# DMA row counts of 80, 128 and 32 and a second issuing engine for the loads of a recommendation kernel on eight cores

## Chip, cores and metric

The kernel runs on the 8 cores of one Trainium2 chip as one program; each core works on its own 256 of the 2048 batch rows, and no core waits for another. The metric is the device time in microseconds of the slowest core, lower is better.

## What is computed

Each batch row has 39 ids, each of which picks a row of 16 numbers from its own table (1000 to 125000 rows long). The 39 x 16 embedding goes through two layers of products of features (a compressed interaction network), the results are summed over the 16 components, joined with 16 dense features, and put through a three-layer perceptron.

```
e  = stack(tbl_f[ids[:, f]])                      # 2048 x 39 x 16
z0 = einsum('bid,bjd->bdij', e, e)                # all pairs of features
cur0 = relu(z0 @ W0)                              # 128 maps: 64 go on, 64 are output
z1 = einsum('bid,bjd->bdij', e, cur0[:, :64])
cur1 = relu(z1 @ W1)                              # 128 maps
z  = sum over the 16 components of [cur0[:, 64:], cur1]
y  = relu(relu([z, dense] @ W_top1 + b_top1) @ W_top2 + b_top2) @ W_top3
```

## The kernel before, in words

A core's 256 batch rows are two tiles of 128. The kernel has a start-up part and then a pipeline.

**Start-up.** SyncE's queue (SP) loads the ids, then the selection matrix of the lookups (`in_sel_hi`, 25 partitions), then the 24 small tables in six groups, "quads" 0 to 5 (line 291, semaphores `small_in[q]`). A quad of tables with 1000 rows is stored as slabs of 125 partitions (quads 0 and 1, four slabs of 512 bytes a partition each, in tile `aa`), a quad with 1250 rows as eight slabs of 79 partitions (quads 2 to 5, 4096 bytes a partition, in tile `vv`). Behind them, on the same queue, come eight more loads (lines 292 to 299): the two halves of W0 (`in_w0a`, `in_w0b`, 117 partitions), the 0/1 matrix `in_sel_x`, W1, the dense features, the last layer's weights and two biases.

For tile 0 the 24 small tables are looked up without a gather: `make_diffs(q)` (line 712) puts id minus row number into PSUM, an engine turns it into a one-hot matrix (VectorE by an equality, line 507; ScalarE by a square and a relu, lines 447 and 449, for the second half of quads 2 to 5), `look_up(q)` (line 731) multiplies it with the quad's slabs, and `pick(q)` on VectorE (lines 519 and 523) keeps the right one of 8 neighbours. TensorE's order is diffs 0, diffs 1, then for each q: diffs q+2, lookup q. `look_up(q)` waits for `small_in[q]` and for the one-hots of quad q. VectorE's order is one-hots 0 and 1, then for each q: one-hots q+2, pick q; after pick 1 it waits for both halves of W0 and adds them (line 652), and the one-hots of quad 4 and pick 2 stand behind that wait. ScalarE's order is its four one-hots, then W0 and W1 rounded (lines 455, 457; they wait for the addition and for W1), then the embedding split into three bf16 parts (`split_high`, line 368, which waits for all six picks).

GpSimd (POOL) meanwhile gathers the other ids, 15 for tile 0 and 39 for tile 1, each by one indirect DMA (line 335), 54 in all. Its other work, the subtraction of line 345, stands behind the last gather.

**Pipeline.** Eight chunks (2 tiles x 4 quarters of the 16 components) go through layer 0 and layer 1, cut into units. For a unit, TensorE spreads the embedding over partitions (line 770), VectorE multiplies (line 573), ScalarE and GpSimd split the product into a rounded part and a rest (lines 412 and 345) except in the first units, and TensorE contracts it with the weights (line 799). Between the layers SP copies layer 0's output into the tile `vv` (line 306) and shifted rows of `aa` (line 313), by DMA. The first two chunks' layer 0 and the first chunk's layer 1 use no split, so GpSimd's first subtraction belongs to the third chunk.

Of the kernel before, what the change touches and what calls it, by code (L numbers as in the profile page):

```python
# [24 lines left out]
L, H = 128, 64  # L25
DENSE = 16
M1, M2 = 512, 256
TILE = 128
TILES = B // TILE
DQ = 4  # L30
CHUNK = DQ * TILE
# [5 lines left out]

R0, B0, V0 = 3, 2, 4
ROWS0 = R0 * F
PAIRS0 = [(b, v) for b in range(B0) for v in range(V0) if R0 * (V0 * b + v) < (F + 1) // 2]  # L40
ROWSA = ROWS0 + R0 * (V0 - 1)
N0 = len(PAIRS0)

# [64 lines left out]
SLABS = [(n, s * -(-k // -(-k // 128)), -(-k // -(-k // 128))) for n, k in enumerate(BLOCKS) for s in range(-(-k // 128))]  # L108
NS = len(SLABS)

SEL_AT = [sum(k for _, _, k in SLABS[:s]) for s in range(NS + 1)]

QUAD = 512 // (LO * D)
# [37 lines left out]
def build(nc, ids, ids_small, tables, small, sel_x, sel_hi, lo_steps, w0a, w0b, w1, dense_t, wts, wt3, b1, b2, out):  # L151
# [3 lines left out]
    with ctx:  # L155
# [2 lines left out]


        selx = sb("selx", [128, sel_x.shape[1]], bf16)  # L160
        w0 = sb("w0", [ROWS0, N0, L], f32)
        w1s = sb("w1s", [128, T1, V1, L], f32)
        w0h, w0l = sb("w0h", [ROWS0, N0, L], f32r), sb("w0l", [ROWS0, N0, L], f32r)
        w1h, w1l = sb("w1h", [128, T1, V1, L], f32r), sb("w1l", [128, T1, V1, L], f32r)
# [18 lines left out]
        lo_mask = sb("lo_mask", [128, max(LOOKED * LO, M2)], f32)  # L183


        aa = sb("aa", [ROWSA, V0, CHUNK], f32)
        vv = sb("vv", [128, 2, V1, CHUNK], f32)
        zz = sb("zz", [128, ZRING, ZV, CHUNK], f32)
        ph, pl = sb("ph", [128, PRING, PV, CHUNK], f32r), sb("pl", [128, PRING, PV, CHUNK], f32r)
# [14 lines left out]


        flat = lambda x: x[:, :, :, :].rearrange("p r v c -> p (r v c)")
        w0t = flat(zz)[0:ROWS0, 0:N0 * L].rearrange("p (n l) -> p n l", l=L)
        onehot = flat(zz)[:, N0 * L:N0 * L + len(ONEHOTS) * CHUNK].rearrange("p (g x) -> p g x", x=CHUNK)
        small_aa = aa[:, 0:QUAD, :].rearrange("p v (n x) -> p (v n) x", x=LO * D)
        small_vv = vv[:, :, :, :].rearrange("p k v (n x) -> p (k v n) x", x=LO * D)  # L210
        in_aa = QUAD_SLABS[2][0]
        small_s = lambda s, n=1: small_aa[:, s:s + n, :] if s < in_aa else small_vv[:, s - in_aa:s - in_aa + n, :]
        selh = wt[0:LOOKED + 1, 0:-(-SEL_AT[-1] // 2)].bitcast(bf16)
        picked = [sum1, s0h]

        ps = lambda name: ctx.enter_context(nc.psum_tensor(name, [128, 512], f32))
# [64 lines left out]
        with nc.Block() as block:  # L281

            @block.sync
            def _(sp):
                sp.dma_start(ids_s[:, :, :], ids.rearrange("(t p) f -> p t f", p=TILE)).then_inc(ids_in, 16)
                sp.dma_start(ids_t[:, :], ids_small).then_inc(ids_t_in, 16)
                sp.dma_start(selh[:, 0:SEL_AT[-1]], sel_hi).then_inc(look_in, 16)
                sp.dma_start(lo_at[:, :], lo_steps).then_inc(look_in, 16)
                for q, slabs in enumerate(QUAD_SLABS):
                    k, a, b = SLABS[slabs[0]][2], slabs[0], slabs[-1] + 1  # L290
                    sp.dma_start(small_s(a, b - a)[0:k, :, :], small[0:k, a:b, :]).then_inc(small_in[q], 16)
                sp.dma_start(w0[:, :, :], w0a).then_inc(w0_in, 16)
                sp.dma_start(w0t, w0b).then_inc(w0_in, 16)
                sp.dma_start(selx[:, :], sel_x).then_inc(selx_in, 16)
                sp.dma_start(w1s[:, :, :, :], w1).then_inc(w1_in, 16)
                sp.dma_start(feat0[H:H + DENSE, :], dense_t).then_inc(mlp_in, 16)
                sp.dma_start(wt3_s[:, :], wt3).then_inc(mlp_in, 16)
                sp.dma_start(b1_s[:, :], b1).then_inc(mlp_in, 16)
                sp.dma_start(b2_s[:, :], b2).then_inc(mlp_in, 16)

                def lay_h(c):

                    sp.wait_ge(h_made, c + 1)
                    for v in range(V1):
                        rows = s0h[H + J1 * v:H + J1 * (v + 1), :].unsqueeze(1).to_broadcast([J1, A1, CHUNK])
                        sp.dma_start(vv[:, c % 2, v, :], rows).then_inc(h_laid, 16)  # L306

                def lay_aa(c):

                    sp.wait_ge(copies_taken, 2 * c + 2)  # L310
                    for v in range(V0 - 1):
                        at = R0 * (V0 - 1 - v)
                        sp.dma_start(aa[0:ROWS0, v, :], aa[at:at + ROWS0, V0 - 1, :]).then_inc(aa_laid, 16)

                lay_h(0)
                for c in range(1, CHUNKS):
                    if c + 1 < CHUNKS:
                        lay_aa(c + 1)
                    lay_h(c)
                    if c == 1:  # L320

                        for by_act in range(2):
                            sp.wait_ge(diffs_made[by_act], sum(g[2] == by_act for g in ONEHOTS))
                        sp.dma_start(wt[:, :], wts).then_inc(mlp_in, 16)
                for t in range(TILES):

                    sp.wait_ge(y_taken, t + 1)
                    sp.dma_start(out[:, t * TILE:(t + 1) * TILE], ys[:, t * TILE:(t + 1) * TILE]).then_inc(out_sent, 16)
                sp.wait_ge(out_sent, 16 * TILES)
# [26 lines left out]
            def _(act):  # L356
# [23 lines left out]
                def take_a(c):  # L380
                    act.wait_ge(copies_made, 2 * c + 2)
                    if c:

                        act.wait_ge(zz_made, LAST_B[c - 1] + 1)
                        if count(LAST_B[c - 1] + 1, "d"):
                            act.wait_ge(d_made, count(LAST_B[c - 1] + 1, "d"))
                    nc.scalar.activation(aa[:, V0 - 1, :], copied_a[0:ROWSA, :], ACT.Copy).then_inc(copies_taken, 1)

                def take_shift(c):

# [51 lines left out]
                def make_onehot(g):  # L442
# [5 lines left out]
                    act.wait_ge(squares_made, n + 1)  # L448
                    nc.scalar.activation(onehot[0:k, g, :], onehot[0:k, g, :], ACT.Relu, bias=1.0, scale=-1.0).then_inc(onehots_made[1], 1)

                for g, x in enumerate(ONEHOTS):
                    if x[2]:
                        make_onehot(g)
                act.wait_ge(w0_added, 1)
                nc.scalar.activation(w0h[:, :, :], w0[:, :, :], ACT.Copy).then_inc(w0_high, 1)
                act.wait_ge(w1_in, 16)
                nc.scalar.activation(w1h[:, :, :, :], w1s[:, :, :, :], ACT.Copy).then_inc(w1_high, 1)
                split_high(0)
# [41 lines left out]
            def _(dve):  # L500
# [145 lines left out]
                for q in range(QUADS):  # L646
                    if q + 2 < QUADS:
                        make_onehots(q + 2)
                    pick(q)
                    if q == 1:  # L650
                        dve.wait_ge(w0_in, 32)
                        nc.vector.tensor_tensor(w0[:, :, :], w0[:, :, :], w0t, ALU.add).then_inc(w0_added, 1)
                split_rest(0)
                split_rest(1)
                split_last(0)
# [2 lines left out]
                for u in range(U):  # L658
                    if u == FIRST_B[1]:
                        take_shifts(1)  # L660
                    if u == B0 + 1:
                        add_up0(0)
                    if u == W0_AT:
                        dve.wait_ge(w0_high, 1)
                        nc.vector.tensor_tensor(w0l[:, :, :], w0[:, :, :], w0h[:, :, :].bitcast(f32), ALU.subtract).then_inc(w0_split, 1)
                    if u == W1_AT:
                        dve.wait_ge(w1_high, 1)
                        nc.vector.tensor_tensor(w1l[:, :, :, :], w1s[:, :, :, :], w1h[:, :, :, :].bitcast(f32),
                                                ALU.subtract).then_inc(w1_split, 1)
                    product(u)  # L670
                    if u and u - 1 != LAST_B[0]:
                        rest_d(u - 1)
                    product_d(u)
                    if u == LAST_B[0]:
                        rest_d(u)
                    for c in range(1, CHUNKS):
                        if u == LAST_B[c] + AHEAD:
                            add_up0(c)
                    for c in range(CHUNKS - 1):
                        if u == LAST_O[c] + 1 + AHEAD:  # L680
                            add_up1(c)
                    if u == LAST_B[Q - 1] + 1 + AHEAD:
                        fold(0, sum0, feat0, H, sums0_made, 1, feat0_made)
                    if u == LAST_O[Q - 1] + 2 + AHEAD:
                        fold(0, sum1, feat1, L, sums1_made, 2, feat1_made)
                    if u == LAST_B[CHUNKS - 1] + 1 + AHEAD:
                        fold(1, sum0, feat0, H, sums0_made, 3, feat0_made)
                    if u == SLOT[Q - 3] + SPLIT_AT + 1 + AHEAD:
                        split_rest(2)
                    if u == SLOT[Q - 3] + SPLIT_AT + 3 + AHEAD:  # L690
                        split_last(2)
# [9 lines left out]
            def _(pe):  # L701
                def make_diffs(q):

                    for g, (quad, slabs, by_act) in enumerate(ONEHOTS):
# [4 lines left out]

                            (pe.wait_ge(squares_made, n - 1) if by_act else pe.wait_ge(onehots_made[0], n - 1))  # L710
                        for m, s in enumerate(slabs):
                            last = nc.tensor.matmul(diff_bank(by_act, n)[0:k, m * TILE:(m + 1) * TILE], selh[:, SEL_AT[s]:SEL_AT[s] + k],  # L712
                                                    hi_one[:, :], start=True, stop=True)
                        last.then_inc(diffs_made[by_act], 1)

# [213 lines left out]

def _indices():  # L930

    w0a = np.full((ROWS0, N0), -1)
    w0b = np.full((ROWS0, N0), -1)
    for p, (b, v) in enumerate(PAIRS0):
        for m in range(ROWS0):
            r, i = divmod(m, F)
# [38 lines left out]

def _block_selections():

    x = np.zeros((LOOKED + 1, SEL_AT[-1]), np.float32)
    for s, (n, block, k) in enumerate(SLABS):
        x[n, SEL_AT[s]:SEL_AT[s] + k] = 1  # L980
        x[LOOKED, SEL_AT[s]:SEL_AT[s] + k] = -(block + np.arange(k))
# [56 lines left out]
```

## Time and profile before

| | us |
|---|---|
| median of 3 timed runs | 323.87 (322.65 to 324.68) |
| span of the slowest core in the profiled execution | 318.4 (core 7) |
| spans of all cores in it | 304.4 to 318.4 |

The span is counted from the first to the last instruction of the kernel. For the profiled execution the page gives the span and no other total; the three timed runs lie 4.2 to 6.3 us above the slowest core's span and 12.4 to 14.5 us above that of core 1, the slowest of cores 0 to 3. The page is that of core 7; rows of other cores are from the same execution. In the rows, PE is TensorE's matmul, PEld its weight load, DVE VectorE, ACT ScalarE, POOL GpSimd, SPq SyncE's queue. Text in square brackets is the engine's idle time before the instruction and what ended it.

### The profile page before, as it was taken

How to read it: one execution, taken by the hardware profiler on the slowest of the kernel's cores; microseconds unless marked ns; L12 is line 12 of the kernel's file. 1: busy time of each engine (PE TensorE's matmuls, PEld its weight loads, DVE VectorE, ACT ScalarE, POOL GpSimd, SP SyncE). 2: the span in 40 equal slices, each digit the busy share in tenths (PEclk: the TensorE clock that was granted, in tenths of full speed). 3: DMA queues.
4: the chain of work that ended last, by engine and by line, in shares of the span. 5: the costliest groups of instructions: out<-in, count | busy, mean ns of one | idle time of the engine just before them, and what ended most of it. 6: DMA issues, size and time to landing. Idle time of an engine off the chain costs nothing.

```text
span 318.4 us, 2585 instructions; the slowest of 8 cores (304.4 to 318.4 us)
## 1 busy us (share of the span) xinstructions
PE 231.5 (73%) x912; PEld 153.1 (48%) x912; DVE 202.9 (64%) x193; ACT 117.9 (37%) x137; POOL 192.1 (60%) x105
## 2 busy tenths in 40 slices
PE   4911011101895993999992999899899799996996
PEld 2711110100772441445771667576566477674775
DVE  3100100000855976999588998977999978999803
ACT  1010000100617211045667545755625755727401
POOL 5777777740000000049877796997959995987920
PEclk9999999999997998999998799999999999999999
DMA  3211117310000061850540081080180081250000
GB/s 61 61 32 32 33 39 224 114 25 0 2 0 0 0 108 27 190 164 0 146 80 0 4 196 22 30 183 11 45 176 4 15 192 19 28 104 0 2 0 0
DMA packets 10910, 18.85 MB, mean 59 GB/s; under 512 B 2581, under 2 KB 3487, under 8 KB 10642
## 3 DMA queue, kind: packets, MB, share of 16 engines
q1 hardware_dynamic: 9170, 18.25, 24.3%
q0 software_dynamic: 1728, 0.45, 1.6%
q8 instruction: 7, 0.11, 0.1%
q14 instruction: 5, 0.04, 0.0%
HBM read 5.99 MB, written 0.00 MB: 19 GB/s over the span
## 4 chain that ended last, share of the span: by engine, by line
PE 40%; issue 27%; DVE 18%; ACT 6%; DMA 5%; SPq 3%; DVEq 0%; ACTq 0%
PE cur L799 28%; DVE zz L573 11%; PE spread L731 4%; DMA vv<-s0h 4%; DVE spread L581 2%; PE spread L770 2%; SPq L306 2%; ACT parts L368 2%; ACT parts L373 2%; DMA lo_at<-in_lo_steps 1%; DVE half L617 1%; PE cur L712 1%; DVE parts L537 1%; PE copied_a L752 1%; DVE dl L587 1%
## 5 line engine op out<-in xcount | busy, mean ns | idle before, releaser
L345 POOL TENSOR_TENSOR pl<-zz,ph 128x1536 fp32r<-128x1536 f32 (+3 forms) x47 | 140.8, 3026 | 95.1 <-ACT ph L412 95.1
L412 ACT ACTIVATE ph<-zz 128x1536 fp32r<-128x1536 f32 (+3 forms) x47 | 61.1, 1300 | 71.2 <-DVE zz L573 65.6
L573 DVE TENSOR_TENSOR zz<-spread,vv 128x1536 f32<-128x1536 f32 (+1 forms) x40 | 75.2, 1884 | 8.6 <-DMA vv<-s0h 7.3
L335 POOL DMA_INDIRECT emb<-in_tbl,ids_s x54 | 51.1, 947 | 16.7 <-issue 14.3
L731 PE MATMUL spread<-vv,zz 79*128 79x128 f32 x64 | 16.6, 415 | 39.4 <-issue 39.4
L799 PE MATMUL cur<-ph,w1h 128*128 128x512 f32 x103 | 42.8, 416 | 0.4 <-POOL pl L345 0.4
L799 PE MATMUL cur<-ph,w1l 128*128 128x512 f32 x103 | 40.7, 395 | 0.0
L799 PE MATMUL cur<-pl,w1h 128*128 128x512 f32 x103 | 40.6, 394 | 0.0
L731 PEld LDWEIGHTS spread<-vv,zz 79*128 79x128 f32 x64 | 14.8, 322 | 39.7 <-issue 39.6
L799 PE MATMUL cur<-zz,w 117*128 117x512 f32 x68 | 33.8, 626 | 0.0
L573 DVE TENSOR_TENSOR zz<-spread,aa 117x1536 f32<-117x1536 f32 (+2 forms) x16 | 29.0, 1816 | 5.5 <-PE spread L770 5.3
L799 PE MATMUL cur<-zz,w1s 128*128 128x512 f32 x54 | 26.4, 616 | 0.0
L587 DVE TENSOR_TENSOR dl<-spread,dh 128x512 fp32r<-128x512 f32 (+1 forms) x36 | 24.4, 679 | 1.8 <-ACT dh L419 1.6
L770 PE MATMUL spread<-xs,selx 128*128 128x512 bf16 (+1 forms) x56 | 21.6, 398 | 5.3 <-DVE zz L573 4.9
L799 PEld LDWEIGHTS cur<-ph,w1h 128*128 128x128 f32 x103 | 19.3, 188 | 6.5 <-issue 1.2
L799 PEld LDWEIGHTS cur<-ph,w1l 128*128 128x128 f32 x103 | 19.3, 188 | 5.6 <-issue 1.2
L419 ACT ACTIVATE dh<-spread 128x512 fp32r<-128x512 f32 (+1 forms) x36 | 21.1, 586 | 1.7 <-DVE spread L581 1.1
L519 DVE TENSOR_TENSOR s0h<-spread,lo_mask 128x512 f32<-128x512 f32 x3 | 2.1, 694 | 30.8 <-remote 29.2
L799 PEld LDWEIGHTS cur<-pl,w1h 128*128 128x128 f32 x103 | 19.3, 187 | 4.7
L581 DVE TENSOR_TENSOR spread<-spread,vv 128x512 f32<-128x512 f32 x30 | 20.7, 689 | 0.2
L519 DVE TENSOR_TENSOR sum<-spread,lo_mask 128x512 f32<-128x512 f32 x3 | 2.1, 692 | 26.3 <-remote 25.6
L799 PEld LDWEIGHTS cur<-zz,w 117*128 117x128 f32 x68 | 12.9, 199 | 10.6 <-issue 9.7
(103 smaller groups left out, 288.7 us busy)
## 6 DMA issues: line engine op xcount, KB each, us to landing
vv<-s0h SPq DMA_DIRECT2D x32, 256.0 KB, 5.8
aa<-aa SPq DMA_DIRECT2D x18, 234.0 KB
w1s<-in_w SPq DMA_DIRECT2D x1, 1280.0 KB
vv<-in_small SPq DMA_DIRECT2D x4, 316.0 KB
wt<-in_wts SPq DMA_DIRECT2D x1, 1024.0 KB
emb<-in_tbl,ids_s POOLq DMA_INDIRECT x54
aa<-in_small SPq DMA_DIRECT2D x2, 250.0 KB
w<-in_w0a SPq DMA_DIRECT2D x1, 409.5 KB
```

The lines of the kernel that those rows point to most:

```text
L306: sp.dma_start(vv[:, c % 2, v, :], rows).then_inc(h_laid, 16)
L335: nc.gpsimd.indirect_dma_start(emb[:, t, f, :], None, tables[f], bass.IndirectOffsetOnAxis(ap=ids_s[:, t, f:f + 1], axis=0),).then_inc(row ...
L345: nc.gpsimd.tensor_tensor(pl[0:rows, p, 0:n, :], zz[0:rows, u % ZRING, 0:n, :], ph[0:rows, p, 0:n, :].bitcast(f32), ALU.subtract).then_inc ...
L368: nc.scalar.activation(part(0, a, b), by_field(emb[:, t, :, :], a, b), ACT.Copy).then_inc(high_split, 1)
L412: nc.scalar.activation(ph[0:rows, p, 0:n, :], zz[0:rows, u % ZRING, 0:n, :], ACT.Copy).then_inc(high_p, 1)
L419: nc.scalar.activation(dh[0:rows, d % DRING, :], spread[u % AHEAD][0:rows, :], ACT.Copy).then_inc(high_d, 1)
L573: nc.vector.tensor_tensor(zz[0:rows, u % ZRING, 0:n, :], one, other, ALU.mult).then_inc(zz_made, 1)
L581: nc.vector.tensor_tensor(bank, bank, other_of(u, whole(u)), ALU.mult).then_inc(d_made, 1)
L587: nc.vector.tensor_tensor(dl[0:rows, d % DRING, :], spread[u % AHEAD][0:rows, :], dh[0:rows, d % DRING, :].bitcast(f32), ALU.subtract).the ...
L731: last = nc.tensor.matmul(spread[q % AHEAD][:, at:at + LO * D], onehot[0:k, g, m * TILE:(m + 1) * TILE], small_s(s)[0:k, 0, :], start=bloc ...
L770: nc.tensor.matmul(spread[u % AHEAD][0:rows, :], selx[:, at:at + rows], xs[:, c % Q, :], start=True, stop=True).then_inc(spreads_made, 1)
L799: last = nc.tensor.matmul(acc[:, :], w[0:rows, :], x[0:rows, :], start=first and n == 0, stop=final and n == len(terms) - 1)
```

## The change

Tiles and transfers get more partitions: the slabs of quads 0 and 1 are loaded with 128 instead of 125, those of quads 2 to 5 with 80 instead of 79, both halves of W0 with 128 instead of 117, and the selection matrix with 32 instead of 25. What computes still uses the old row counts. The eight loads that stood last on SP's start-up list are issued by ScalarE, ahead of its first one-hot; SP's list ends with the six quads.

```diff
+ROWSW = 128
+SEL_ROWS = 32
-        w0 = sb("w0", [ROWS0, N0, L], f32)
+        w0 = sb("w0", [ROWSW, N0, L], f32)
-        aa = sb("aa", [ROWSA, V0, CHUNK], f32)
+        aa = sb("aa", [128, V0, CHUNK], f32)
-        w0t = flat(zz)[0:ROWS0, 0:N0 * L].rearrange("p (n l) -> p n l", l=L)
+        w0t = flat(zz)[0:ROWSW, 0:N0 * L].rearrange("p (n l) -> p n l", l=L)
-        selh = wt[0:LOOKED + 1, 0:-(-SEL_AT[-1] // 2)].bitcast(bf16)
+        selh = wt[0:SEL_ROWS, 0:-(-SEL_AT[-1] // 2)].bitcast(bf16)
@@ SyncE
-                    sp.dma_start(small_s(a, b - a)[0:k, :, :], small[0:k, a:b, :]).then_inc(small_in[q], 16)
-                sp.dma_start(w0[:, :, :], w0a).then_inc(w0_in, 16)
-                sp.dma_start(w0t, w0b).then_inc(w0_in, 16)
-                sp.dma_start(selx[:, :], sel_x).then_inc(selx_in, 16)
-                sp.dma_start(w1s[:, :, :, :], w1).then_inc(w1_in, 16)
-                sp.dma_start(feat0[H:H + DENSE, :], dense_t).then_inc(mlp_in, 16)
-                sp.dma_start(wt3_s[:, :], wt3).then_inc(mlp_in, 16)
-                sp.dma_start(b1_s[:, :], b1).then_inc(mlp_in, 16)
-                sp.dma_start(b2_s[:, :], b2).then_inc(mlp_in, 16)
+                    rows = 16 * -(-k // 16)
+                    sp.dma_start(small_s(a, b - a)[0:rows, :, :], small[0:rows, a:b, :]).then_inc(small_in[q], 16)
@@ ScalarE, ahead of the loop over ONEHOTS
+                act.dma_start(w0[:, :, :], w0a).then_inc(w0_in, 16)
+                act.dma_start(w0t, w0b).then_inc(w0_in, 16)
+                act.dma_start(selx[:, :], sel_x).then_inc(selx_in, 16)
+                act.dma_start(w1s[:, :, :, :], w1).then_inc(w1_in, 16)
+                act.dma_start(feat0[H:H + DENSE, :], dense_t).then_inc(mlp_in, 16)
+                act.dma_start(wt3_s[:, :], wt3).then_inc(mlp_in, 16)
+                act.dma_start(b1_s[:, :], b1).then_inc(mlp_in, 16)
+                act.dma_start(b2_s[:, :], b2).then_inc(mlp_in, 16)
@@ host arrays
-    w0a = np.full((ROWS0, N0), -1)
-    w0b = np.full((ROWS0, N0), -1)
+    w0a = np.full((ROWSW, N0), -1)
+    w0b = np.full((ROWSW, N0), -1)
-    x = np.zeros((LOOKED + 1, SEL_AT[-1]), np.float32)
+    x = np.zeros((SEL_ROWS, SEL_AT[-1]), np.float32)
```

The lines left out of this diff cut the wider tiles back to their old rows where an engine reads or writes them.

## Rows read from the trace of the kernel before

**Rows 1.** Spans and granted TensorE clock of the cores

```profile
core 0: 308.8 us, clock 0.889
core 1: 310.2 us, clock 0.890
core 2: 304.4 us, clock 0.966
core 3: 305.0 us, clock 0.966
core 4: 313.7 us, clock 0.978
...
core 7: 318.4 us, clock 0.979
```

**Rows 2.** Timeline of core 0, start-up, TensorE, SP queue and VectorE

```profile
3.23 30.55 SPq L291 DMA_DIRECT2D vv<-in_small  x4
...
15.97 0.63 PE L712 MATMUL copied_x<-hi_one,wt 25*79 25x128 bf16 x4
...
22.99 3.78 PE L731 MATMUL spread<-vv,zz 79*128 79x128 f32 x16 [6.40 <-DMA vv<-in_small]
...
27.15 0.63 PE L712 MATMUL copied_a<-hi_one,wt 25*79 25x128 bf16 x4
...
33.82 12.56 SPq L292 DMA_DIRECT2D w<-in_w0a  x1
35.65 3.78 PE L731 MATMUL spread<-vv,zz 79*128 79x128 f32 x16 [7.87 <-DMA vv<-in_small]
...
55.28 3.04 SPq L299 DMA_DIRECT2D b_s<-in_b  x1
65.15 1.09 DVE L652 TENSOR_TENSOR w<-w,zz 117x896 f32<-117x896 f32 x1 [47.78 <-DMA zz<-in_w0b]
...
66.94 7.17 PE L731 MATMUL spread<-vv,zz 79*128 79x128 f32 x32 [27.50 <-issue]
...
75.96 3.07 ACT L368 ACTIVATE parts<-emb 128x160 bf16<-128x160 f32 x2 [4.56 <-DVE emb L523]
```

**Rows 3.** Stretches of core 0, engines' busy time, then clock, DMA share, GB/s

```profile
7.00:8.00 1.00, 1.00 (x9) 0.70 (x8) 0.63 (x3) 0.00 (x0) 0.82 (x1) 1.00 0.59 134
...
20.00:30.00 10.00, 4.78 (x24) 4.33 (x24) 0.00 (x0) 1.22 (x2) 7.56 (x9) 1.00 0.12 32
...
56.00:57.00 1.00, 0.00 (x0) 0.00 (x0) 0.00 (x0) 0.00 (x0) 0.69 (x2) 1.00 0.89 311
```

**Rows 4.** Timeline of core 0, ScalarE's first square and GpSimd's first subtraction

```profile
10.62 0.59 ACT L447 ACTIVATE zz<-copied_x 79x512 f32<-79x512 f32 x1 [8.60 <-PE copied_x L712]
...
118.37 1.27 POOL L345 TENSOR_TENSOR pl<-zz,ph 117x512 fp32r<-117x512 f32 x1 [47.56 <-ACT ph L412]
```

**Rows 5.** Pipeline as one stretch, of core 0 and then of core 2

```profile
86.00:310.00 224.00, 210.49 (x742) 140.44 (x749) 177.78 (x161) 100.90 (x119) 140.00 (x47) 0.85 0.28 62
...
86.00:305.00 219.00, 195.85 (x749) 127.83 (x747) 181.16 (x162) 100.69 (x119) 140.71 (x47) 0.95 0.29 63
```

**Rows 6.** Timeline of core 7, start-up

```profile
23.35 0.80 PE L731 MATMUL spread<-vv,zz 79*128 79x128 f32 x2 [4.63 <-issue]
...
28.37 0.37 PE L731 MATMUL spread<-vv,zz 79*128 79x128 f32 x1 [2.54 <-issue]
...
31.28 0.37 PE L731 MATMUL spread<-vv,zz 79*128 79x128 f32 x1 [2.54 <-issue]
...
61.87 0.59 ACT L447 ACTIVATE zz<-copied_a 79x512 f32<-79x512 f32 x1 [43.18 <-remote]
...
81.52 10.61 PE L731 MATMUL spread<-vv,zz 79*128 79x128 f32 x48 [0.42 <-issue]
...
93.99 3.06 ACT L368 ACTIVATE parts<-emb 128x160 bf16<-128x160 f32 x2 [6.91 <-issue]
```

**Rows 7.** The gathers of line 335 on core 7: ns, then first and last start

```profile
L335 POOL DMA_INDIRECT emb<-in_tbl,ids_s x54: 940/944/1091, 2.8 to 67.3; - x54
```

More of the change, by code:

```diff
@@ L386, in take_a @@
                             act.wait_ge(d_made, count(LAST_B[c - 1] + 1, "d"))
-                    nc.scalar.activation(aa[:, V0 - 1, :], copied_a[0:ROWSA, :], ACT.Copy).then_inc(copies_taken, 1)
+                    nc.scalar.activation(aa[0:ROWSA, V0 - 1, :], copied_a[0:ROWSA, :], ACT.Copy).then_inc(copies_taken, 1)
                 def take_shift(c):
@@ L454, in _ @@
                 act.wait_ge(w0_added, 1)
-                nc.scalar.activation(w0h[:, :, :], w0[:, :, :], ACT.Copy).then_inc(w0_high, 1)
+                nc.scalar.activation(w0h[:, :, :], w0[0:ROWS0, :, :], ACT.Copy).then_inc(w0_high, 1)
                 act.wait_ge(w1_in, 16)
@@ L651, in _ @@
                         dve.wait_ge(w0_in, 32)
-                        nc.vector.tensor_tensor(w0[:, :, :], w0[:, :, :], w0t, ALU.add).then_inc(w0_added, 1)
+                        nc.vector.tensor_tensor(w0[0:ROWS0, :, :], w0[0:ROWS0, :, :], w0t[0:ROWS0, :, :], ALU.add).then_inc(w0_added, 1)
                 split_rest(0)
@@ L664, in _ @@
                         dve.wait_ge(w0_high, 1)
-                        nc.vector.tensor_tensor(w0l[:, :, :], w0[:, :, :], w0h[:, :, :].bitcast(f32), ALU.subtract).then_inc(w0_split, 1)
+                        nc.vector.tensor_tensor(w0l[:, :, :], w0[0:ROWS0, :, :], w0h[:, :, :].bitcast(f32), ALU.subtract).then_inc(w0_split, 1)
                     if u == W1_AT:
@@ L711, in make_diffs @@
                         for m, s in enumerate(slabs):
-                            last = nc.tensor.matmul(diff_bank(by_act, n)[0:k, m * TILE:(m + 1) * TILE], selh[:, SEL_AT[s]:SEL_AT[s] + k],
+                            last = nc.tensor.matmul(diff_bank(by_act, n)[0:k, m * TILE:(m + 1) * TILE], selh[0:LOOKED + 1, SEL_AT[s]:SEL_AT[s] + k],
                                                     hi_one[:, :], start=True, stop=True)
```

## The prediction

> **What bounds the kernel now.** I read the spans of the cores first. Cores 4 to 7 take longer than cores 0 to 3 at a higher clock [rows 1], so the page's core is not simply the one with the slowest TensorE, and I read a core of each kind.
>
> On core 0 the start-up is a wait for data. TensorE looks up quad 2 at 22.99, quad 3 at 35.65, each after an idle stretch that ends with the landing of `vv` [rows 2]. The spacing is 12.66 us for 79 x 4096 bytes = 324 KB, so 26 GB/s; the stretch from 20 to 30 us moves 32 GB/s in all, the gathers and other packets included, while the 125-row loads moved 134 and the 128-row load of W1 311 [rows 3]. Four such quads end near 23 + 3 x 12.7 = 61 us. The W0 halves stand behind them on the same queue: W0's first issue is held for 12.56 us, and VectorE, whose one-hots of quad 4 stand behind the addition, waits 47.8 us, until 65.15. Then two quads are looked up in 7.17 us and the embedding is split at 75.96 [rows 2]. From there the pipeline runs with TensorE busy 210 of 224 us [rows 5]. So about half of the first 76 us is a transfer problem, and the rest of the span is TensorE.
>
> Core 7 differs: quad 2 starts at 23.35, but the matmuls then come one per 2.9 us (28.37, 31.28) although each takes 0.37 and no transfer is named; ScalarE sat idle 43.18 us before a square; at 81.52 the last 48 go in 10.61 us, and the split follows at 93.99, 18.0 us after core 0's [rows 6]. GpSimd's gathers run through it without any delay, 54 in 2.8 to 67.3 [rows 7]. Whether this slowness belongs to the kernel or to the recording of it, no row decides, and it matters more than anything else below. If it is in the timed runs, they are core 7's 318.4 plus 5.5; if not, they are core 1's 310.2 plus 13.7 [rows 1]. I take the second, because the four cores 0 to 3, with the same program and the same gathers, show none of it.
>
> The Trainium skill, page "Runtime: NRT & Kernel Launch", section "The ~15µs preamble/postamble breakdown", puts 9 to 15 us around a kernel. By that rule 13.7 fits and 5.5 does not; no run here shows it.
>
> **The change part by part**, on core 0's clock.
>
> *Wider transfers.* The rates of rows 3 don't go by bytes: rows of 4096 bytes, the longest of the three small-table forms, move slowest. They go by the number of rows: 79 gives 32 GB/s, 125 gives 134, 128 gives 311. No row shows 80. Its bounds are the 79-row rate and the 128-row rate; I take the latter, since 79 is a prime, 125 has only fives in it, and 80 and 128 share the factor 16, which also is the number of DMA engines the page counts.
>
> The Trainium skill, page "DMA: Bandwidth & Descriptors", section "Why a DMA increments its semaphore by 16 and not by 1", says that a transfer runs on the largest number of engines, up to 16, that divides the row counts of both sides. By that rule 79 rows have 1 engine, 125 and 25 have 5, 117 have 13, and 80, 128 and 32 have 16. The trace agrees for 79, 125 and 128 (32, 134 and 311 GB/s).
>
> With it the start-up loads are, in KB: SP 39 + 12 + 226 + 4 + 2 x 256 + 4 x 320 = 2073, ScalarE 2 x 448 + 282 + 1280 + 20 = 2478. If both queues share alike at 300 GB/s from 3 us on, quad 2 (1113 KB of SP's and as much of the other) lands at about 10.6 us and everything at 18.5. TensorE is free for quad 2 when diffs 4 end, at 15.97 + 0.63 = 16.60 [rows 2]. So the transfers are hidden. At half that rate quad 2 lands at 18.2 and quad 5 at 34: it costs 3 to 4 us, the upper bound.
>
> *The eight issues on ScalarE.* On SP the seven after the first took from 33.82 + 12.56 = 46.4 to 55.28 + 3.04 = 58.3, so 11.9 us [rows 2]; the first, without a full queue, I price like its neighbours of 0.3 to 0.5. From 0.75 they end near 13, and with a table load of 1.3 us the first square comes near 14.5 instead of 10.62 [rows 4]. TensorE needs that square for the second part of diffs 4 (15.97) and the second activation for lookup 2 at 16.6; with 0.6 + 0.6 us behind 14.5 it is just in time. The issues will be longer where both queues drain at once; bounds are 0 and, with the full-queue hold of 12.56 us added, about 11 (first square near 27). I take 2.0, near the low end, because the hold came from the 26 GB/s transfers ahead in the queue, and these are not in ScalarE's. What SP issues later (lines 306, 313) has long been waiting for data, so the shorter list gives nothing there. ScalarE's roundings of W0 and W1 (0.95 and 2.34) go into its gaps between one-hots.
>
> *Sum.* Lookup 2 starts at 16.6 + 2.0 = 18.6. Then 3.78 for quad 2, 27.15 + 0.63 - 26.7 = 1.1 for diffs 5, 3.78 for quad 3 and 7.17 for quads 4 and 5 [rows 2]: 15.8, so the lookups end at 34.4. VectorE's work for a quad, some 2.4 us, fits below 3.6. From the end of the last lookup to the split it is 75.96 - (66.94 + 7.17) = 1.85: the split comes at 36.3 instead of 75.96. The start-up is 39.7 us shorter, with bounds of 42 (no hold) and 34 (slow sharing and 3 us more hold) in the likely case.
>
> *What is late next.* The gathers. On core 0 GpSimd is idle 47.56 us before its first subtraction at 118.37, so free at 70.8 [rows 4]. It will be wanted at 118.37 - 39.7 = 78.7, 7.9 us later than free. So the cover holds and the whole pipeline moves as a block. The 15 gathers of tile 0 are issued by 3 + 15 x 1.2 = 21 us, before the split at 36. Gathers now run beside layer 0's first units; no row shows a cost of that, and I take none.
>
> *Clock.* Core 0 ran the pipeline at 0.85 of the full clock, core 2 at 0.95 [rows 5], between the levels of 2.4 and 1.2 GHz; their spans differ by 4.4 us [rows 1]. With less idle time before it the clock may move by such a step either way: -4 to +4.
>
> *Total.* 323.87 - 39.7 = 284.2; I forecast 284. In the profile, core 1's span of 310.2 becomes about 270.5. The likely case's own range is 277 to 293.
>
> **Rivals.**
>
> *ScalarE is held by its own queue.* It issues until both queues have drained, and its first square comes at 27. Lookup 2 then starts 11 us late instead of 2: the gain is 39.7 - 9 = 30.7, time 293; with slow sharing on top 297. For: b2's issue took 3.04 us beside W1's transfer, and W0's 12.56 [rows 2]. Against: those had a one-in-ten rate ahead of them.
>
> *Eighty rows are as slow as 79.* Then quad 5 still lands near 61, lookup 5 and the pick follow 3.6 + 1.9 later, at 66 instead of 76: gain 10, time 314. For: no row shows 80. Against: the pattern of rows 3.
>
> *The slowness of core 7 is real and stays.* From about 17 us to 81.5 its TensorE gets a matmul through per 2.9 us whatever has landed. Starting quad 2 at 16.6 instead of 23.35 gives it 6.7 / 2.9 = 2 more of them, worth 2 x 0.22 = 0.5 us after 81.5 [rows 6]. Time 323, no change. For: it is in the recorded execution and sets its span. Against: cores 0 to 3. The stretch ends 14 us after the last gather, and 54 gathers over 81.5 - 2.8 = 78.7 us are one per 1.46, half of TensorE's pace, so it looks tied to the gathers [rows 6, 7], which the change does not touch.
>
> *Slower: ScalarE's issues fall into that slowness.* Place: ScalarE on cores 4 to 7. Eight issues at 1.46 us or more each push its first square from 17 to beyond 29, diffs 4 and lookup 2 wait for it, and TensorE loses up to the 24 matmuls it got through before 81.5; at 0.22 each they cost 5.3 us afterwards: time 329. It decides from 3.2 us, so if ScalarE's first square comes after some 58 us. For: ScalarE once sat 43.18 us. Against: the issues start at 0.75 us, before anything is slow.
>
> **How the numbers follow.** Likely case 0.69; held ScalarE 0.10; slow 80 rows 0.04; no change 0.11; slower 0.06. Faster by over 1%, about the least that a measurement of this kernel can tell from nothing: the first three and a hundredth of the fourth, 0.84; within 1% 0.10; slower 0.06. The range is 277 to 315: the likely case but for its edges (0.67) and the two reduced gains, 0.81.
>
> **What would show it.** Right: on every core quads 2 to 5 are looked up without a `vv<-in_small` wait, 3.6 to 4.9 us apart; W0's addition comes before 20 us; the split of line 368 starts near 36; the DMA row shows 200 to 300 GB/s in the first 20 us and little after; GpSimd still waits for ScalarE, some 8 us, before its first subtraction. A first square of ScalarE well after 16 us would show the held queue; lookups 12 us apart the slow 80 rows; single matmuls 2.9 us apart until 80 on cores 4 to 7, together with a time near 323, the real slowness. The prediction is wrong if the split comes at 36 and the time does not fall: then either the timed runs are not what cores 0 to 3 show, or GpSimd or the clock took the time back.

## The result, and the profile after

The changed kernel takes 327.39 us (326.24 to 330.16, 4 runs), the kernel before in the same runs 324.09 (322.65 to 324.68, 4 runs): a ratio of 1.0138 with a 95% interval of 1.0092 to 1.0184, 1.4% slower. The forecast was 284. Ratios and intervals below leave out the runs in which one die ran several per cent longer at a lower granted clock: one of the twelve of the only-wider kernel (335.48 us) and all four of the kernel with tile 1's gathers later, which gets no ratio.

The spans of the cores after, in the profiled execution:

```profile
core 0: 321.1 us, clock 0.973
core 1: 324.4 us, clock 0.968
...
core 4: 268.6 us, clock 0.962
...
core 6: 264.6 us, clock 0.974
core 7: 270.9 us, clock 0.962
die 0 (median of its cores): 323.1 us, clock 0.971
die 1 (median of its cores): 268.6 us, clock 0.962
```

One die has the gain, the other has none. That execution took 326.24 us, 1.8 above its slowest core, and in each of the four timed runs the time is the slowest core's span plus 1.8 or 1.9. The 39 executions of the kernel before that ran beside the experiments say the same: the time is the slowest span plus 1.5 or 1.6, the cores of one die end with 302 to 307 us at most, and the other die's slowest core with 319 to 324. Before, the longer spans stood on cores 4 to 7 [rows 1], after on cores 0 to 3; on the chips of the experiments it was sometimes the one die and sometimes the other. Below, the die whose cores show the single matmuls of rows 6 is called the held die, the other the free one. A "remote" in a row is a releaser that the profile finds in no instruction of that core.

Core 4, a free core, in the timeline (start, us, instruction, idle time before it):

```profile
5.52 1.05 ACTq L454 DMA_DIRECT2D b_s<-in_b  x1
6.60 1.28 ACT L443 ACT_TABLE_LOAD   x1 [6.60 <-issue]
7.45 1.09 POOL L331 DMA_INDIRECT emb<-in_tbl,ids_s  x1 [7.00 <-DMA ids_s<-in_ids]
...
13.23 1.08 PE L716 MATMUL cur<-hi_one,wt 25*125 25x128 bf16 x8 [8.75 <-DMA lo_at<-in_lo_steps]
...
17.16 0.59 ACT L443 ACTIVATE zz<-copied_x 79x512 f32<-79x512 f32 x1 [9.28 <-PE copied_x L716]
...
23.07 3.78 PE L735 MATMUL spread<-vv,zz 79*128 79x128 f32 x16
...
27.78 10.61 PE L735 MATMUL spread<-vv,zz 79*128 79x128 f32 x48
...
40.25 3.07 ACT L364 ACTIVATE parts<-emb 128x160 bf16<-128x160 f32 x2 [8.04 <-issue]
...
82.80 1.27 POOL L341 TENSOR_TENSOR pl<-zz,ph 117x512 fp32r<-117x512 f32 x1 [4.26 <-ACT ph L408]
```

Against rows 2: the waits for `vv<-in_small` are gone, quad 2 is looked up at 23.07 without idle time before it, quads 3 to 5 follow in one piece, and the split comes at 40.25 instead of 75.96. Against rows 4: ScalarE's first square comes at 17.16 instead of 10.62, and GpSimd is idle 4.26 us instead of 47.56 before its first subtraction.

The timeline of core 1, on the held die, against rows 6 and 7:

```profile
4.91 1.09 POOL L331 DMA_INDIRECT emb<-in_tbl,ids_s  x1 [4.46 <-DMA ids_s<-in_ids]
...
15.04 1.08 PE L716 MATMUL cur<-hi_one,wt 25*125 25x128 bf16 x8 [10.55 <-DMA lo_at<-in_lo_steps]
...
31.27 0.59 ACT L443 ACTIVATE zz<-copied_x 79x512 f32<-79x512 f32 x1 [25.15 <-remote]
...
40.72 0.37 PE L735 MATMUL spread<-vv,zz 79*128 79x128 f32 x1 [2.54 <-issue]
...
43.63 0.37 PE L735 MATMUL spread<-vv,zz 79*128 79x128 f32 x1 [2.54 <-issue]
...
76.41 0.59 ACT L443 ACTIVATE zz<-copied_a 79x512 f32<-79x512 f32 x1 [43.88 <-remote]
...
83.67 10.61 PE L735 MATMUL spread<-vv,zz 79*128 79x128 f32 x48
...
96.13 3.08 ACT L364 ACTIVATE parts<-emb 128x160 bf16<-128x160 f32 x2 [7.17 <-issue]
```

The stretch is the one of core 7 before: a matmul per 2.9 us, then the last 48 in 10.61 us, from here on called the burst. It ends at 83.67 instead of 81.52, 2.15 us later; the first gather starts at 4.91 instead of 2.84, 2.07 us later. The splits of cores 0 to 3 come at 95.1 to 97.4, those of cores 4 to 7 before at 87.6 to 94.0. On all eight cores the first gather starts at 4.8 to 8.0 instead of 2.8 to 3.1.

The transfers, as stretches of core 1 (after the busy times of PE, PEld, DVE, ACT and POOL come the clock, the DMA share and GB/s):

```profile
4.00:8.00 4.00, 0.48 (x2) 0.00 (x0) 0.70 (x3) 1.28 (x1) 2.55 (x3) 1.00 1.03 227
8.00:12.00 4.00, 0.00 (x0) 0.00 (x0) 0.00 (x0) 0.00 (x0) 3.19 (x4) 1.00 0.99 276
...
16.00:20.00 4.00, 4.00 (x19) 2.41 (x18) 1.01 (x2) 0.00 (x0) 3.19 (x4) 1.00 1.04 214
20.00:30.00 10.00, 4.52 (x25) 3.69 (x24) 0.69 (x1) 0.00 (x0) 7.84 (x9) 1.00 0.23 39
```

The bulk of the loads moves at 214 to 276 GB/s and is over soon after 20 us, where rows 3 show 32. So the transfers are wide on the held die too, as forecast; its engines don't use it.

### The profile page after: what moved, and what is told of

Same layout as the page of the kernel before. It is cut to its first block, busy times and chain, and to the rows that moved or that the text cites. A ratio compares the mean times of both kernels' runs of the same rounds, so it can differ in the third digit from the quotient of the medians.

```text
span 324.4 us, 2585 instructions; the slowest of 8 cores (264.6 to 324.4 us)
## 1 busy us (share of the span) xinstructions
PE 235.2 (73%) x912; PEld 155.5 (48%) x912; DVE 203.5 (63%) x193; ACT 118.0 (36%) x137; POOL 192.0 (59%) x105
## 4 chain that ended last, share of the span: by engine, by line
PE 30%; DVE 18%; issue 6%; DMA 5%; SPq 4%; ACT 3%; DVEq 0%; ACTq 0%
PE cur L803 26%; DVE zz L577 11%; DMA vv<-s0h 5%; SPq L302 3%; DVE spread L585 3%; SPq L309 1%; PE spread L774 1%; DVE half L621 1%; DVE parts L541 1%; ACT parts L369 1%; DVE dl L591 1%; DVE feat L624 1%; DVE sum L600 1%; PE copied_a L756 1%; DVE s0h L600 0%
## 5 line engine op out<-in xcount | busy, mean ns | idle before, releaser
L735 PE MATMUL spread<-vv,zz 79*128 79x128 f32 x64 | 16.5, 411 | 39.7 <-issue 39.7
L803 PE MATMUL cur<-ph,w1h 128*128 128x512 f32 x103 | 43.5, 422 | 0.4 <-POOL pl L341 0.4
L803 PE MATMUL cur<-ph,w1l 128*128 128x512 f32 x103 | 41.4, 402 | 0.0
L803 PE MATMUL cur<-zz,w1s 128*128 128x512 f32 x54 | 27.6, 641 | 0.0
L803 PE MATMUL cur<-dh,w1h 128*128 128x512 f32 x30 | 17.6, 586 | 0.0
```

What stands on the lines that cost most here:

```text
L735: last = nc.tensor.matmul(spread[q % AHEAD][:, at:at + LO * D], onehot[0:k, g, m * TILE:(m + 1) * TILE], small_s(s)[0:k, 0, :], start=bloc ...
L803: last = nc.tensor.matmul(acc[:, :], w[0:rows, :], x[0:rows, :], start=first and n == 0, stop=final and n == len(terms) - 1)
```

## The experiments

**Theories.** A: the held stretch is a price per gather. The 54 gathers follow each other at 1.21 us, and each takes about 1.45 us of something that the other engines of that die need to go on; the stretch ends at the first gather's start + 1.45 us for each gather, whatever has landed. B (rival): it is a matter of the other engines' own instructions or of the loads beside them, and then it doesn't follow the count of the gathers. And for the 3 us that the change costs: ScalarE's loads put off the landing of the ids, and with it the first gather (C), or ScalarE's eight issues fall into the stretch (D, the recorded rival).

**Fewer gathers.** The changed kernel with 15 gathers (tile 1's 39 left out) and with 30 (the 24 small-table gathers of tile 1 left out); in both the embedding of tile 1 is set to zero where it isn't gathered.

```diff
-GATHERED = [range(0 if t else LOOKED, F) for t in range(TILES)]
+GATHERED = [range(LOOKED, F), range(0)]             # 15 gathers
+GATHERED = [range(LOOKED, F), range(LOOKED, F)]     # 30 gathers
```

> The changed kernel with the 39 gathers of tile 1 left out (its embedding is zero), so 15 of 54 remain. Theory A, the slow stretch of one die is made by the gathers, 1.45 us each from the first one's start: it ends near 5 + 15 x 1.45 = 27 us instead of 83.7, hardly after the lookups could have run anyway, and the slowest core falls from 324 to about 275 us, the other die stays near 265 to 270. Theory B, the slow stretch comes from something else at the start (the loads, or the recording alone): it still ends near 83 and the slowest core stays near 324.

> The changed kernel with the 24 gathers of tile 1's small tables left out, so 30 of 54 remain. Theory A: the slow stretch ends near 5 + 30 x 1.45 = 48 us, the split comes near 60 instead of 96, the slowest core near 289 us: on the line between 15 and 54 gathers. Theory B: as with 54, near 324 us.

Measured: 273.65 us with 15 (ratio 0.8476, 0.8413 to 0.8538) and 295.64 with 30 (0.9157, 0.9096 to 0.9217). The held die's spans are 270.6 to 273.2 and 287.8 to 294.6, the free die's 265.8 to 268.9 and 267.9 to 270.5. The timeline of core 5, on the held die, with 15:

```profile
5.09 1.09 POOL L331 DMA_INDIRECT emb<-in_tbl,ids_s  x1 [4.64 <-DMA ids_s<-in_ids]
...
28.24 3.75 PE L737 MATMUL spread<-vv,zz 79*128 79x128 f32 x16
...
45.40 3.06 ACT L365 ACTIVATE parts<-emb 128x160 bf16<-128x160 f32 x2 [8.04 <-issue]
```

and with 30:

```profile
5.01 1.09 POOL L331 DMA_INDIRECT emb<-in_tbl,ids_s  x1 [4.56 <-DMA ids_s<-in_ids]
...
49.88 10.61 PE L736 MATMUL spread<-vv,zz 79*128 79x128 f32 x48
...
62.35 3.06 ACT L364 ACTIVATE parts<-emb 128x160 bf16<-128x160 f32 x2 [7.77 <-issue]
```

From 30 gathers to 54 the burst goes from 49.88 to 83.67 (core 1 of the changed kernel, first gather equally near 5): 33.8 / 24 = 1.41 us a gather; from the first gather, 44.9 / 30 = 1.50 and (83.67 - 4.91) / 54 = 1.46. Over all four held cores of the run with 30 it is 1.41 to 1.59 us a gather from the first one. The stretch follows the count. A holds, B falls.

**The loads after the ids.** The changed kernel, but ScalarE issues its eight loads only when the ids and the look-up steps have landed.

```diff
+                act.wait_ge(ids_in, 16)
+                act.wait_ge(ids_t_in, 16)
+                act.wait_ge(look_in, 32)
                 act.dma_start(w0[:, :, :], w0a).then_inc(w0_in, 16)
```

> The changed kernel, but ScalarE waits for the ids, the transposed ids, the selection matrix and lo_steps before it issues its eight loads. Theory A with its second half, that the change lost because these loads delay the landing of the ids and so the first gather (4.8 to 8.0 us instead of 3.0): the first gather starts near 3 again, the slow stretch ends 2 to 4 us sooner, the slowest core is about 321 and the time about 323, the same as before the change; on the undisturbed die the first diffs come near 7 instead of 13 to 15 and the spans fall to some 262. Rival: the loss has another place (pipeline, clock); then the time stays near 327.

Measured: 323.62 us (12 runs), ratio to before 1.0011 (0.9977 to 1.0045). The loss is gone. The timeline of core 0, free, and below the dots of core 5, held:

```profile
2.98 1.09 POOL L331 DMA_INDIRECT emb<-in_tbl,ids_s  x1 [2.53 <-DMA ids_s<-in_ids]
...
6.03 1.08 PE L719 MATMUL cur<-hi_one,wt 25*125 25x128 bf16 x8 [1.55 <-DMA lo_at<-in_lo_steps]
...
33.05 3.06 ACT L364 ACTIVATE parts<-emb 128x160 bf16<-128x160 f32 x2 [8.03 <-DVE emb L530]
...
2.96 1.09 POOL L331 DMA_INDIRECT emb<-in_tbl,ids_s  x1 [2.51 <-DMA ids_s<-in_ids]
...
81.45 9.77 PE L738 MATMUL spread<-vv,zz 79*128 79x128 f32 x45 [0.35 <-issue]
...
93.07 3.07 ACT L364 ACTIVATE parts<-emb 128x160 bf16<-128x160 f32 x2 [6.10 <-issue]
```

With the gathers back at 2.96 the burst is back at 81.45 (2.96 + 54 x 1.45 = 81.3). ScalarE's issues now stand later, between 6.0 and 10.9 us; D would have made that worse. C holds, and it holds core by core: over the twenty held cores of the kernels before, changed, with the loads after the ids, only wider and only moved, first gathers start anywhere from 2.84 to 8.01 us, and the burst starts 78.5 to 79.8 us behind a core's own first gather on odd cores and 74.3 to 76.0 us behind it on even ones, 1.45 to 1.48 and 1.38 to 1.41 us for each of the 54. On the free die the split comes at 33.05 instead of 40.25.

**One part alone.** Only wider (the eight loads stay on SP, behind the quads), and only moved (old row counts, ScalarE issues), both shown against the changed kernel.

```diff
 # only wider: SP's list as before, with 128 and 80 rows
+                sp.dma_start(w0[:, :, :], w0a).then_inc(w0_in, 16)
-                act.dma_start(w0[:, :, :], w0a).then_inc(w0_in, 16)
 ...
 # only moved: rows as before
-                    sp.dma_start(small_s(a, b - a)[0:rows, :, :], small[0:rows, a:b, :]).then_inc(small_in[q], 16)
+                    sp.dma_start(small_s(a, b - a)[0:k, :, :], small[0:k, a:b, :]).then_inc(small_in[q], 16)
```

> Only the wider transfers; the eight loads stay on SP's queue behind the quads. Theory A: the ids are not delayed, the first gather starts near 3, the slow die is as before the change, 322 to 324 us in time, ratio 0.995 to 1.00, while the undisturbed die's cores fall to 263 to 270. Rival, the wider transfers themselves cost the 3 us: time near 327.

> Only the eight loads moved to ScalarE; the transfers keep 125, 79, 117 and 25 rows. Theory A: the ids land later as in the changed kernel, the first gather starts near 4.5 to 7, the slow die ends its slow stretch 2 to 3 us later than before, time 325 to 327, ratio 1.005 to 1.015. On the fast die the quads still land 12.7 us apart, the split comes near 66 us and the spans are near 295. Rival, only both edits together cost: ratio 1.00.

Measured, only wider: 323.39 us (12 runs), ratio 1.000 (0.9966 to 1.0034). Its free die spans 260.2 to 262.1 us, as good as the 257.0 to 263.3 of the loads after the ids: once the transfers are wide, issuing the eight loads elsewhere gives nothing. Only moved: 328.68 us (5 runs), ratio 1.0171 (1.0150 to 1.0192), a little above the 1.005 to 1.015 expected; the free die spans 298.6 to 300.5, against 300.0 to 306.5 in the nine executions of before on the same chip. It carries the whole loss and a small part of the gain. My 66 us for its free split was too early: it came at 74.88 on core 5, since the last 79-row quad lands at 69, and not near 61, where before's spacing puts it. On its core 1, held:

```profile
6.62 1.09 POOL L327 DMA_INDIRECT emb<-in_tbl,ids_s  x1 [6.17 <-DMA ids_s<-in_ids]
...
86.03 10.61 PE L731 MATMUL spread<-vv,zz 79*128 79x128 f32 x48
```

First gather 3.8 us later than before's 2.84, burst 4.5 later than its 81.52.

**Tile 1's gathers later.** The loads after the ids, and GpSimd's 39 gathers of tile 1 wait for the last pick, so that the start-up has 15 beside it.

```diff
                 for t in range(TILES):
+                    if t:
+                        pool.wait_ge(picks_made, QUADS)
```

> The kernel of e3_loads_after_ids, but GpSimd waits for all six picks before tile 1's 39 gathers. Theory A: the slow stretch follows the gathers. On the slow die the start-up is clean but for a short stretch behind 15 gathers (to about 25 us), the split comes near 40 us instead of 94, and then TensorE is slow inside the pipeline, up to about 40 + 39 x 1.45 = 97 us; both dies have GpSimd busy with gathers to about 86. Time 300 to 320. Theory C, that slowness belongs to the start-up whatever is gathered there: the pipeline from 50 to 97 runs as on the fast die.

Measured: 306.91 us (306.19 to 307.85, 4 runs) beside 322.94 for before. The held die's splits come early (40.35 on core 1), and its spans are still 286.3 to 304.3, the free die's 260.3 to 267.5. Stretches of core 1, the second one also of free core 4, and the end of the hold on core 1:

```profile
40.00:60.00 20.00, 16.45 (x55) 6.96 (x53) 11.24 (x11) 9.53 (x10) 15.41 (x16) 0.91 0.06 6
60.00:90.00 30.00, 4.37 (x7) 1.70 (x7) 1.76 (x1) 0.00 (x0) 22.08 (x24) 0.58 0.07 7
...
60.00:90.00 30.00, 26.02 (x64) 12.03 (x66) 27.87 (x22) 9.27 (x12) 23.80 (x24) 0.89 0.45 102
...
95.84 0.59 ACT L400 ACTIVATE s0h<-cur 64x512 f32<-64x512 f32 x1 [37.23 <-remote]
```

From 60 to 90 us, with 24 gathers, TensorE is busy 4.37 us of 30; free core 4 has 26.02 in the same stretch with the same 24 gathers. The hold has moved into the pipeline, and it looks different there: ScalarE and VectorE stand still until 95.84, and TensorE, which waits for VectorE, until 99.65. Tile 1's first gather starts at 40.54, so the end is 1.42 us a gather behind it, 1.46 on core 3. The granted clock falls to 0.50 once TensorE stands still and is 0.50 up to 105, so the 306.91 us hold more than the wait. The stretch belongs to the gathers, not to the start-up's instructions.

**The gathers spaced out.** The loads after the ids, and between two gathers GpSimd fills a scratch tile; nothing else is changed, all 54 gathers remain. With 256, 700 and 420 elements a partition; the last only behind the first 44.

```diff
-                        gather(t, f)
 ...
+                    gather(t, f)
+                    if n < 44:
+                        if n:
+                            pool.wait_ge(paced, n)
+                        nc.gpsimd.memset(pace[:, 0:420], 0.0).then_inc(paced, 1)
```

> The kernel of e3_loads_after_ids with a memset of 128 x 256 on GpSimd after each gather, so that a gather is issued every 1.5 to 1.8 us instead of 1.21. Theory A with a queue that takes 1.45 us a gather and only slows the other engines once it is full: with spacing above 1.45 it never fills, the slow stretch is gone on all cores, gathers end at 85 to 100 us, GpSimd's first subtraction is late by that much against 79, and the time falls to 275 to 290. If instead each gather costs the other engines its 1.45 us whatever the spacing: the stretch ends later than 82 and the time is 325 or more.

> As e7_paced_256 with a memset of 128 x 700, spacing about 2.0 to 2.4 us, gathers up to 110 to 130 us. Theory A with a queue: no slow stretch, GpSimd is what the pipeline waits for, time 290 to 310 on all cores alike. Otherwise: still slower than 325.

> The kernel of e3_loads_after_ids with a memset of 128 x 420 on GpSimd after each of the first 44 gathers and none after the last ten: about 1.74 us a gather, gathers end near 92 us. Theory A with a queue: 1.62 was just too fast for the odd cores of the slow die (their splits near 51 instead of 33), 1.95 was enough on all cores but held GpSimd to 108. So no slow stretch on any core, GpSimd late by 0 to 3 us, spans 264 to 272 on all, time 270 to 275. If odd cores are still slow: 280 to 287.

Measured: with 256, 287.08 us (ratio 0.8887, 0.8865 to 0.8910): cores 0 and 2 of the held die span 266.4 and 266.5 like the free die's 264.4 to 265.4, but cores 1 and 3 still 285.8 and 282.0. The gathers of its core 1 while the small tables are looked up:

```profile
13.27 0.95 POOL L333 DMA_INDIRECT emb<-in_tbl,ids_s  x1 [0.17 <-issue]
...
14.71 0.95 POOL L333 DMA_INDIRECT emb<-in_tbl,ids_s  x1 [0.16 <-issue]
```

That is a gather per 1.44 us, just faster than the 1.45 to 1.48 us that the hold lasts for each gather on odd cores and slower than the 1.38 to 1.41 of even ones, which fits who is still held. (The spacings of 1.62, 1.74 and 1.95 us in the expectation for 420 are all above what the traces show.) So a gather does not cost the other engines its price at any spacing; the hold comes where gathers follow each other faster than that price. With 700 elements a gather comes per 1.8 to 1.9 us and the time is 287.92 (0.8913, 0.8895 to 0.8931), 2 us under what was expected: all eight span 279.6 to 285.7 with splits near 33, and now TensorE on core 0 waits once 19.2 us for GpSimd, whose gathers end too late. With 420 it is 271.62 us (271.21 to 272.32, 4 runs), ratio 0.8401 (0.8372 to 0.8430). Its spans:

```profile
die 0 (median of its cores): 266.9 us, clock 0.955
die 1 (median of its cores): 268.1 us, clock 0.949
```

and the timeline of its core 5:

```profile
9.53 0.95 POOL L333 DMA_INDIRECT emb<-in_tbl,ids_s  x1 [0.17 <-issue]
10.48 0.46 POOL L352 MEMSET pace<- 128x420 f32 x1
11.11 0.95 POOL L333 DMA_INDIRECT emb<-in_tbl,ids_s  x1 [0.16 <-issue]
...
32.92 3.07 ACT L369 ACTIVATE parts<-emb 128x160 bf16<-128x160 f32 x2 [8.04 <-DVE emb L535]
...
88.41 0.94 POOL L333 DMA_INDIRECT emb<-in_tbl,ids_s  x1 [0.27 <-issue]
```

Both dies are alike: with a gather per 1.58 us no core is held, and the last ten, at 1.21 again, don't bring the hold back. The last gather starts at 88.41, a little late for the subtraction behind it: on core 0 TensorE waits for GpSimd's result 4.9 us in all.

**The change with that hold taken away.** The same pacing in the kernel before and in the changed kernel.

> The kernel before the change with the same paced gathers. The slow stretch is gone, and what is left is the start-up that the narrow transfers make: the split at 76 us on all cores, spans 300 to 308, time about 306. That is what the change was forecast against.

> The changed kernel with the same paced gathers. Without the slow stretch the change's gain shows: against e10_before_paced about 306 - 35 = 271, plus up to 5 us because its first gather starts 2 to 5 us later and GpSimd is free only at 95 to 98: 272 to 277. If the change itself were slower by 3 us, it would be 309.

Measured on one chip, beside before's 323.51: before paced 307.58 us (ratio 0.9505, 0.9475 to 0.9536), changed and paced 276.45 (0.8570, 0.8527 to 0.8612). On core 5 the paced kernel before still waits for its quads:

```profile
23.49 3.78 PE L736 MATMUL spread<-vv,zz 79*128 79x128 f32 x16 [6.60 <-DMA vv<-in_small]
36.03 3.78 PE L736 MATMUL spread<-vv,zz 79*128 79x128 f32 x16 [7.76 <-DMA vv<-in_small]
...
76.89 3.07 ACT L373 ACTIVATE parts<-emb 128x160 bf16<-128x160 f32 x2 [4.36 <-issue]
```

and the paced changed one splits 35 us earlier:

```profile
7.31 1.09 POOL L333 DMA_INDIRECT emb<-in_tbl,ids_s  x1 [6.86 <-DMA ids_s<-in_ids]
...
41.85 3.08 ACT L369 ACTIVATE parts<-emb 128x160 bf16<-128x160 f32 x2 [8.04 <-DVE emb L532]
```

| | as it was | gathers paced |
|---|---|---|
| before | 324.1 | 307.6 |
| changed | 327.4 | 276.5 |
| changed, loads after the ids | 323.6 | 271.6 |

The 323.6 was timed beside other runs of before, at 322.96. The change costs 3.3 us where the gathers hold a die, and is worth 31.1 where they don't. The last cell is 16% below before, and the fastest kernel here.

## Why the prediction was wrong

**The step that failed is the first.** "I take the second, because the four cores 0 to 3, with the same program and the same gathers, show none of it." The timed runs are not core 1's 310.2 plus 13.7: they are the slowest core's span plus some 1.5 to 1.9, and that core is on the held die in all four runs of the changed kernel and in the 39 of before whose spans are on record. The time of a program that ends with its slowest core is set by what the slow cores do; four good cores speak for a difference between dies, not against the stretch being real. The row that should have decided was in the text: 54 gathers over 78.7 us are one per 1.46, "so it looks tied to the gathers", and the spans before said 318.4. With that step the other way the forecast would have been the rival "real and stays", 323, which had 0.11.

The Trainium skill, page "Runtime: NRT & Kernel Launch", section "The ~15µs preamble/postamble breakdown", was read for it: 9 to 15 us around a kernel. Here the time lies 1.8 to 1.9 us above the slowest span, in all four runs of the changed kernel; the measurement decides.

**The sign.** That rival said no change; the result is 1.4% slower. The recorded slower rival put the loss at ScalarE's issues, from a first square beyond 29 on. The first square did come at 31.27 on core 1, but not because of the issues: they ended at 4.8 there (6.6 on core 4), before anything was held, and the loss went away when they stood later (the loads after the ids). The cause is a step in none of my cases: the ids. I had SP's first loads land as before, since they are issued first; beside 2.5 MB of ScalarE's loads they landed about 2 to 5 us later, GpSimd's first gather waits for them, and the held stretch shifts with it nearly one to one (+2.07 and +2.15 on core 1 against core 7; +3.8 and +4.5 with the move alone; within 1.7 us on all twenty held cores, taken by odd and even).

On this the Trainium skill speaks, page "DMA: Bandwidth & Descriptors", section "Issuing engines are not separate DMA queues": transfers started by ScalarE, SyncE or GpSimd run on the same 16 engines and interleave, and a second issuing engine saves only the time of the issues. The runs agree: first gather 4.8 to 8.0 instead of 2.8 to 3.1, and the free die of "only wider" at 260.2 to 262.1 beside 257.0 to 263.3 with the loads on ScalarE.

**Wider transfers: right.** 80- and 128-row loads together move at 214 to 276 GB/s on core 1 where 79 rows made 32, and no lookup waits for a quad. No stretch holds 80-row loads alone, so that they go like 128 is shown only as far as the mixture shows it; the rival of the slow 80 rows is out.

**ScalarE's issues: sized wrong, twice, in opposite ways.** Forecast 2.0 us of hold, first square 14.5, split 36.3. On core 4 the issues ended at 6.6 instead of 13, with no hold. But the first diffs waited until 13.23 for a small load that stands behind the ids (`lo_at`, 4 KB of look-up steps, now beside the bulk); where the bulk waits for these loads they start at 6.03. The first square came 6.5 us later than rows 4 have it, and the split at 40.25. Without that delay it is at 33.05, 3.2 before the forecast. The other free cores are at 40.1 to 42.4.

**What is late next: right, narrower.** GpSimd was idle 4.26 us before its first subtraction on core 4 (forecast 7.9): its gathers started 4.5 us late and the split came 4 later. The pipeline moved as a block, and the free die's clock was 0.962 to 0.974 in the profile; in one of the four timed runs it was 0.84 to 0.90, with spans of 270.9 to 281.8. The free die's spans of 264.6 to 270.9 in the profile look like what the sum gave for core 1, 270.5, but two misses cancel in that: the split came 4 us late, and from the split to the end core 4 took 228 us where core 1 before took 234, at a clock of 0.962 against 0.890. That part is luck.

So the mechanism was priced on four cores that don't set the time. In the paced pair, where no core is held, the change gives 31.1 us against the 39.7 of the sum; the difference includes the late ids and GpSimd's own pacing, and with the loads after the ids the pair gives 307.58 - 271.62 = 36.0.

## What to carry to other kernels

Price a change on the cores that end last, and ask what they have in common before calling their slowness an artefact: a stretch whose length is a fixed time per instruction of some other engine points to a mechanism, and leaving out some of those instructions tests it. A load on another engine's queue is not out of the way: hold bulk loads back until the small ones that start everything have landed. A row of gathers issued as fast as GpSimd can may hold the other engines; if there is slack behind it, space it out just enough.

## What the runs showed of the hardware

Gathers at one per 1.21 us, on all eight cores, hold up TensorE, ScalarE and VectorE on one die, 1.38 to 1.48 us for each of 54 gathers (1.41 to 1.59 with 30), while the gathers themselves show no delay (54 from 4.9 to 69.4 us on core 1 after); the hold outlasts the last gather by 14 us there. It looks like a queue that fills at 1.21 and drains at 1.45 us a gather; that is argued from the slopes and from the pacing, not seen. At one per 1.58 us or more the hold is gone on all cores; at one per 1.44 (the 256-element fill) it was gone on the even cores of the held die and not on the odd ones, and before, too, the even ones left it first and in all 39 executions the slowest core was an odd one (splits at 87.64 and 88.03 against 93.13 and 93.99). Which die is held went with the chip: the experiments ran on three, and on each of them every execution with all 54 gathers unspaced held the same die (cores 4 to 7 on two of them, with 23 and 7 executions of before, cores 0 to 3 on the third, with 9). So the two profiles of the result, with cores 4 to 7 held before and 0 to 3 after, do not show that the change moved the hold.

What the shared thing is stays open. So does whether it needs the recording: every run here, timed ones too, lists the spans of its cores, and the times fit them, so no run shows the kernel without a record of it. One gather with several ids for each partition, which would leave fewer of them, was not tried.
